# Gate and up as one fp32 product each instead of three products of high and low parts

### Which function is being tuned?

```python
def fp4_quant_dequant(x):            # blocks of 16 along the last dim
    xb = x.reshape(x.shape[:-1] + (x.shape[-1] // 16, 16))
    scale = jnp.maximum(jnp.max(jnp.abs(xb), axis=-1, keepdims=True) / 6.0, 1e-12)
    xn = xb / scale
    q = _GRID[jnp.searchsorted(_MID, jnp.abs(xn))] * jnp.sign(xn) * scale
    return q.reshape(x.shape)

def fp4_linear(x, w):
    return jnp.einsum('bsk,nk->bsn', fp4_quant_dequant(x), fp4_quant_dequant(w))

gate = fp4_linear(x, w_gate)         # x: 296 tokens per core x 256, w: 704 x 256
y = fp4_linear(x, w_up)
h = jax.nn.silu(gate) * y
return fp4_linear(h, w_down)         # w: 256 x 704
```

### Which lines change?

The high and low copies of the gate and up weights and of the tokens become one fp32 copy each. The negative identity, the products with it, the second copies, the padding memsets, their semaphores, and two idle products that kept TensorE busy ahead of the first token subtraction are taken out. The gate and up products take the fp32 copies.

```diff
-        gu_t = [sb(f"gu_t{part}", [P, KC, 2 * INNER], F32R) for part in range(2)]
+        gu_t = sb("gu_t", [P, KC, 2 * INNER])
-        x_dqt = [sb(f"x_dqt{part}", [P, TILES, KC, P], F32R) for part in range(2)]
+        x_dqt = sb("x_dqt", [P, TILES, KC, P])
...
-                nc.scalar.activation(x_dqt[0][:, j, :, 0:n],
-                                     banks[bank][:, 0:KC * P].rearrange("p (k n) -> p k n", k=KC)[:, :, 0:n],
-                                     ACT.Copy).then_inc(s_xhi, 1)
-
-            def x_rest(j):
...
-                act.wait_ge(s_xrest, j + 1)
-                nc.scalar.activation(x_dqt[1][:, j, :, 0:n],
+                nc.scalar.activation(x_dqt[:, j, :, 0:n],
                                      banks[bank][:, 0:KC * P].rearrange("p (k n) -> p k n", k=KC)[:, :, 0:n],
                                      ACT.Copy).then_inc(free[bank], 1)
...
                 for dst, src, w in w_copies(part):
-                    nc.scalar.activation(gu_t[0][:, k, dst:dst + w], banks[bank][:, src:src + w],
-                                         ACT.Copy).then_inc(s_wt, 1)
-
-            def weights_rest(part, k):
...
-                    ins = nc.scalar.activation(gu_t[1][:, k, dst:dst + w], banks[bank][:, src:src + w], ACT.Copy)
+                    ins = nc.scalar.activation(gu_t[:, k, dst:dst + w], banks[bank][:, src:src + w], ACT.Copy)
                 ins.then_inc(free[bank], 1)
...
                 for k in range(KC):
-                    for a, w in ((0, 0), (0, 1), (1, 0)):
-                        last = nc.tensor.matmul(ps[0:n, 0:2 * cn], x_dqt[a][:, j, k, 0:n],
-                                                gu_t[w][:, k, 2 * c0:2 * (c0 + cn)],
-                                                start=(k == a == w == 0), stop=((k, a) == (KC - 1, 1)))
+                    last = nc.tensor.matmul(ps[0:n, 0:2 * cn], x_dqt[:, j, k, 0:n], gu_t[:, k, 2 * c0:2 * (c0 + cn)],
+                                            start=(k == 0), stop=(k == KC - 1))
                 last.then_inc(done, 1)
...
             turn_x(0)
-            keep_busy(2, "dt", 1)
-            leave_x_rest(0)
             turn_down(1)
             turn_down(3)
             gate_up(0, 0)
             gate_up(0, 1)
             turn_x(1)
             gate_up(0, 2)
-            leave_x_rest(1)
```

More of the change, by code:

```diff
@@ L17 @@
 BF16 = mybir.dt.bfloat16
-F32R = mybir.dt.float32r
 ALU = mybir.AluOpType
@@ L155, in build @@
         ident = sb("ident", [P, P])
-        minus = sb("minus", [P, P], F32R)
         pos = sb("pos", [P, C])
@@ L239, in build @@
         s_prep = sem("small_vectors_ready")
-        s_wt = sem("weight_high_part_ready")
-        s_rest = sem("weight_low_part_left")
-        s_minus = sem("negative_identity_ready")
         s_bn1 = [sem(f"ln1_stats_step{j}") for j in range(TILES)]
@@ L252, in build @@
         s_u2 = sem("x_normed")
-        s_pad = sem("x_padded")
-        s_xhi = sem("x_high_part_ready")
-        s_xrest = sem("x_low_part_left")
         s_silu = sem("silu_ready")
@@ L348, in constants @@
                         nc.gpsimd.memset(first[:, k], 0.0).then_inc(s_decay, 1)
-                for j in range(TILES):
-                    pad = x_dqt[0][:, j, :, COUNT[j]:COUNT[j] + 1]
-                    nc.gpsimd.memset(pad.bitcast(F32), 0.0).then_inc(s_pad, 1)
                 pool.wait_ge(s_const, CONSTANTS)
@@ L535, in x_out @@
                 act.wait_ge(full[bank], used + 1)
-                nc.scalar.activation(x_dqt[0][:, j, :, 0:n],
-                                     banks[bank][:, 0:KC * P].rearrange("p (k n) -> p k n", k=KC)[:, :, 0:n],
-                                     ACT.Copy).then_inc(s_xhi, 1)
-            def x_rest(j):
-                n = COUNT[j]
-                bank, used = bank_of("xt", j)
-                act.wait_ge(s_xrest, j + 1)
-                nc.scalar.activation(x_dqt[1][:, j, :, 0:n],
+                nc.scalar.activation(x_dqt[:, j, :, 0:n],
                                      banks[bank][:, 0:KC * P].rearrange("p (k n) -> p k n", k=KC)[:, :, 0:n],
@@ L572, in weights_out @@
                 for dst, src, w in w_copies(part):
-                    nc.scalar.activation(gu_t[0][:, k, dst:dst + w], banks[bank][:, src:src + w],
-                                         ACT.Copy).then_inc(s_wt, 1)
-            def weights_rest(part, k):
-                bank, used = bank_of("wt", part, k)
-                act.wait_ge(s_rest, KC * part + k + 1)
-                for dst, src, w in w_copies(part):
-                    ins = nc.scalar.activation(gu_t[1][:, k, dst:dst + w], banks[bank][:, src:src + w], ACT.Copy)
+                    ins = nc.scalar.activation(gu_t[:, k, dst:dst + w], banks[bank][:, src:src + w], ACT.Copy)
                 ins.then_inc(free[bank], 1)
-            def negative_identity():
-                act.wait_ge(s_const, CONSTANTS)
-                nc.scalar.activation(minus[:, :], ident[:, :], ACT.Copy, scale=-1.0).then_inc(s_minus, 1)
             def silu_table():
@@ L600, in _ @@
             load_vectors()
-            negative_identity()
             decay_tables()
@@ L629, in _ @@
             silu_table()
-            weights_rest(0, 1)
-            weights_rest(1, 0)
-            weights_rest(0, 0)
             weights_out(1, 1)
@@ L637, in _ @@
             weights_out(2, 1)
-            weights_rest(1, 1)
             magnitude(6)
-            weights_rest(2, 0)
             weights_out(3, 0)
-            weights_rest(2, 1)
             weights_out(3, 1)
             x_norm(1)
-            weights_rest(3, 0)
             x_out(0)
             keep_residual(1)
-            weights_rest(3, 1)
-            x_rest(0)
             magnitude(7)
@@ L659, in _ @@
             gate(0, 2)
-            x_rest(1)
             magnitude(9)
@@ L669, in _ @@
             h_out(0, 0)
-            x_rest(2)
             magnitude(12)
@@ L1108, in turn_x @@
                 last.then_inc(done, 1)
[L1110 to L1121, removed]
             def gate_up(j, p):
@@ L1182, in turn_weights @@
                     last.then_inc(done, 1)
[L1184 to L1194, removed]
             def turn_down(n):
@@ L1213, in _ @@
             turn_z(0)
-            leave_rest(0, 0)
-            leave_rest(0, 1)
             keep_busy(5, "wt", 1, 0)
@@ L1225, in _ @@
             project(1, 'k')
-            leave_rest(1, 0)
             project(1, 'v')
             turn_weights(2)
-            leave_rest(1, 1)
             mix_out(1)
-            leave_rest(2, 0)
             turn_weights(3)
-            leave_rest(2, 1)
             mix_out(2)
-            leave_rest(3, 0)
-            leave_rest(3, 1)
             turn_x(0)
-            keep_busy(2, "dt", 1)
-            leave_x_rest(0)
             turn_down(1)
@@ L1251, in _ @@
             gate_up(1, 1)
-            leave_x_rest(2)
             turn_h(0, 0)
```

### What did one profiled run look like?

One profiled execution on the slowest core, in us unless ns is written; L12 is line 12 of the kernel. 1 busy time (PEld: TensorE's weight loads), 2 busy tenths in 40 slices (PEclk: granted clock), 3 DMA queues, 4 the chain that ended last, 5 costly groups with the idle time before them and its releaser, 6 DMA issues. The chain is left out here.

```text
span 77.7 us, 1174 instructions; the slowest of 8 cores (76.2 to 77.7 us)
## 1 busy us (share of the span) xinstructions
PE 62.9 (81%) x332; PEld 50.4 (65%) x332; DVE 59.0 (76%) x158; ACT 44.0 (57%) x128; POOL 45.8 (59%) x82
## 2 busy tenths in 40 slices
PE   0990399999994925899987399799999999999930
PEld 0980377788693914898887297678878578555510
DVE  0085604199999999999999979679999999996020
ACT  4999000019969690485992897996865654333200
POOL 6100049562899998076358699922858998984000
PEclk9999999999999999759999999999999999999996
DMA  0969999998100000000000000000000000020201
GB/s 11 292 153 245 273 318 326 361 315 297 75 0 0 13 0 0 0 8 0 0 0 0 0 0 0 0 0 8 0 0 0 0 0 0 0 59 0 59 0 39
DMA packets 2405, 5.54 MB, mean 71 GB/s; under 512 B 440, under 2 KB 1120, under 8 KB 2272
## 3 DMA queue, kind: packets, MB, share of 16 engines
q1 hardware_dynamic: 2256, 5.47, 23.8%
q10 hardware_dynamic: 144, 0.01, 0.1%
HBM read 5.18 MB, written 0.30 MB: 71 GB/s over the span
## 5 line engine op out<-in xcount | busy, mean ns | idle before, releaser
L1045 PE MATMUL bank<-w_t,patch_t 128*111 128x256 f32 (+1 forms) x36 | 11.0, 468 | 3.2 <-DMA patch_t<-in_patches 3.2
L1138 PE MATMUL bank<-gu_t,x_dqt 128*111 128x512 f32 (+3 forms) x54 | 12.8, 383 | 0.0
L1045 PEld LDWEIGHTS bank<-w_t,patch_t 128*111 128x111 f32 (+1 forms) x36 | 7.5, 212 | 5.9 <-DMA patch_t<-in_patches 3.5
L1138 PEld LDWEIGHTS bank<-gu_t,x_dqt 128*111 128x111 f32 (+1 forms) x54 | 8.4, 164 | 2.3
L1168 PE MATMUL bank<-dn_t,h_dqt 128*111 128x256 f32 (+3 forms) x36 | 9.1, 386 | 0.0
L707 DVE TENSOR_REDUCE bank<-gu_nat 128x48 f32<-128x768 f32 (+1 forms) x4 | 3.5, 890 | 7.0 <-DMA gu_nat<-in_w_gate_up 7.0
L529 ACT ACTIVATE q_abs<-gu_nat 128x768 bf16<-128x768 f32 (+1 forms) x4 | 3.2, 794 | 9.8 <-DVE gu_nat L726 9.8
L1084 PE MATMUL bank<-mixed,att_t 128*128 128x111 f32 (+1 forms) x32 | 5.6, 323 | 3.0 <-DVE mixed L793 2.0
L734 DVE TENSOR_SCALAR q_abs<-q_abs 111x256 bf16<-111x256 bf16 (+5 forms) x15 | 6.9, 459 | 1.2 <-ACT q_abs L529 0.9
L1030 PE MATMUL bank<-ident 128*128 128x128 f32 x30 | 5.7, 360 | 2.0 <-POOL cst L344 2.0
L1084 PEld LDWEIGHTS bank<-mixed,att_t 128*128 128x128 f32 x32 | 4.9, 205 | 3.4 <-issue 3.3
(11 more groups left out here) (107 smaller groups left out, 160.4 us busy)
## 6 DMA issues: line engine op xcount, KB each, us to landing
gu_nat<-in_w_gate_up SPq DMA_DIRECT2D x3, 384.0 KB, 8.4
att_t<-in_w_mix SPq DMA_DIRECT2D x1, 1024.0 KB, 11.6
w_t<-in_w_embed SPq DMA_DIRECT2D x2, 384.0 KB, 6.8
dn_nat<-in_w_down SPq DMA_DIRECT2D x1, 704.0 KB, 12.6
patch_t<-in_patches SPq DMA_DIRECT2D x2, 333.0 KB, 7.9
gu_nat<-in_w_gate_up SPq DMA_DIRECT2D x1, 256.0 KB, 9.2
patch_t<-in_patches SPq DMA_DIRECT2D x1, 222.0 KB, 8.5
out<-res SPq DMA_DIRECT2D x2, 96.0 KB
```

The costliest lines, as they stand in the source:

```text
L1045: nc.tensor.matmul(ps[0:n, 0:C], patch_t[:, at:at + n], w_t[:, c, :], start=(c == 0), stop=False)
L1138: last = nc.tensor.matmul(ps[0:n, 0:2 * cn], x_dqt[a][:, j, k, 0:n], gu_t[w][:, k, 2 * c0:2 * (c0 + cn)], start=(k == a == w == 0), stop=( ...
```

### What were the times without the change?

| | before |
|---|---|
| time, median of 3 runs | 79.73 us (79.47 to 80.31) |
| time of the profiled execution | 79.76 us |
| its span on the slowest core | 77.7 us (cores 76.2 to 77.7) |
| TensorE matmul busy | 62.9 us (81% of the span), 332 instructions |
| VectorE busy | 59.0 us (76%), 158 |
| ScalarE busy | 44.0 us (57%), 128 |
| GpSimd busy | 45.8 us (59%), 82 |
| gate and up products (L1138) | 12.8 us busy, 54 products |

### Faster or slower?

The kernel now needs 3.5% more time.

| | before | after |
|---|---|---|
| time, median | 79.83 us (79.47 to 80.31) | 82.6 us (82.06 to 82.69) |
| ratio after to before | | 1.035, 95% interval 1.0254 to 1.0446 |
| time of the profiled execution | 79.76 us | 82.69 us |
| its span on the slowest core | 77.7 us | 80.8 us (cores 77.9 to 80.8) |
| gate and up products, busy | 12.8 us | 17.8 us (15.15 us on cores 0, 1 and 3) |

The kernel before was run once more beside the change; its median moved from 79.73 to 79.83 us by that. The change made the kernel slower by 2.8 us. Ratios and their intervals leave out executions in which one die ran slower than the other, so a ratio can differ a little from the quotient of two medians.

What follows compares the result with a forecast made beforehand. The prediction took VectorE's quantization to set the pace from about 44 us on, so only its idle time could be gained: about 0.5 + 0.4 = 0.9 us, giving 78.8 us, range 78.0 to 80.0 us.

Steps and rivals of the forecast that it cites:

- an fp32 column costs twice a split one: Gate and up products on TensorE: a 512-column piece was to fall from 1.52 to about 1.02 us.
- a saving of 4 us: TensorE, gate and up: nine cheaper pieces were to save some 4 us, besides the subtractions, little of it on the path.
- VectorE sets the pace: From about 44 us on, quantization keeps VectorE busy 6.46, 7.57 and 7.85 of 8 us; only its idle time can be gained.
- The first gate activation could start 1.8 us earlier: ScalarE: without the first tile's low-part copy, ended at 50.3 us, the activation at 52.06 could start near 50.3.
- the forecast gain: Whole kernel: about 0.5 + 0.4 = 0.9 us, from VectorE's idle time between 44 and 68 us.
- Its second term, 0.4 us: Gain from VectorE's idle time after 52 us, given as 0.43 us to 60 and 0.15 to 68.
- The clock as the way to the other side: Thinner TensorE stream lowers the granted clock, tail products run at half clock, about 82.5 us; slower by over 1% given 0.13.

### Why was the prediction wrong?

The main cause of the loss is the price of the fp32 product. With the products alone exchanged and everything else of the kernel before kept, the time went from 79.74 to 81.6 us, a ratio of 1.023 (1.0177 to 1.0283), with the clock at 1.00 through gate and up on all cores. With everything else of the change made and three split products kept (fp32r products, as before, here of the high parts alone), it was 79.47 us beside 79.86, a ratio of 0.9965 (0.9928 to 1.0002).

**The step that failed: an fp32 column costs twice a split one.** The prediction took eight records of down products, 256 columns each, for eight products, at 0.255 us each, and so priced an fp32 piece of 512 columns at 1.02 us against 1.52 us for six split products. But the page of the kernel before shows two records for each fp32 product: the 54 split products of gate and up (L1138) stand as 54, the 18 fp32 down products (L1168) as 36.

```profile
L1138 PE MATMUL bank<-gu_t,x_dqt 128*111 128x512 f32 (+3 forms) x54 | 12.8, 383 | 0.0
L1168 PE MATMUL bank<-dn_t,h_dqt 128*111 128x256 f32 (+3 forms) x36 | 9.1, 386 | 0.0
```

Read as four products, the same eight records give an estimate of about 2.0 us for a piece, more than the 1.52 us of the split products. Measured at full clock, two pieces took 3.60 us, or 1.80 us each. So one fp32 product, 0.90 us, costs about 3.5 split products of 0.254 us, and not two. Gate and up went from 12.8 to 15.15 us of TensorE at full clock, 2.35 us more, where a saving of 4 us had been forecast.

The Trainium skill, page "FP8 and Floating Point Precision", section "TensorE Precision Notes", says that true fp32 takes four passes through the array (high and low halves of both operands, all four combinations). The trace comes near it if a split product is taken as one pass: 0.90 us for one fp32 product is 3.5 times the 0.254 us of a split product of as many columns.

**VectorE sets the pace: only half the picture before, and undone by the change.** The chain of waits did run on VectorE, but TensorE was as full as VectorE in the kernel before: busy 8.00 and 7.87 of 8 us in the stages from 52 to 68 us, where VectorE was busy 7.57 and 7.85. The prediction left that column out, and TensorE had little room for longer products. VectorE's waits for the gate activations were 0.2 us before, 1.9 us with the fp32 products alone, and 4.0 us on the slowest core after the change. A fourth split product in half of the contraction, 1.9 us more of TensorE, cost 0.9 us of the time: about half was hidden, the rest came through.

**The first gate activation could start 1.8 us earlier: wrong as well.** The prediction had it held back by the low-part copies. With those gone and split products kept, it started at 52.12 us instead of 52.06 on the same core, and gate and up began at 50.44 instead of 50.38, since TensorE turns the down weights ahead of them and waits 0.98 us for GpSimd's dequantization of those. Taking out the low parts was worth 0.4 us by the medians, and that is not clear of no difference; the forecast gain was 0.9 us. (Its second term, 0.4 us, stands for idle times of 0.43 and 0.15 us, which add up to 0.58.)

**The clock as the way to the other side: the mechanism is real, the place was not.** The rival by which a thinner stream lets the clock fall was named for the tail, at about 82.5 us; the tail's clock stayed at 1.00. That 82.5 is near the measured 82.6 is chance: it was given for a place where no clock fell, and without the price of the product. After the change the clock was 0.50 from about 49 to 53 us on three cores and 0.81 from about 61 to 68 us on the four cores of one die, and the slowest core had both: its first two pieces took 5.29 us, where a core at full clock needed 3.60. Cores 0, 1 and 3, without these falls during gate and up, ended at 77.9 to 78.6 us, the others at 79.0 to 80.8. Idle products (whose results nothing uses) in TensorE's gaps ahead of gate and up held the clock at 1.00 from 48 us on and brought 82.6 us down to 81.59. So by the medians about 1 us of the 2.8 goes with the clock, and the rest, 1.7 to 1.9 us, with the product.

One stretch shows the parts core by core, whenever a core came to it: from the start of the first gate and up product to the end of the last down product. Before it took 24.2 us on every core, with the fp32 products alone exchanged 26.0, and with the rest of the change and three split products 23.5 to 23.9. After the change it took 25.5 us on the three cores without a fall in it, 27.2 on the core with the fall to 0.50 alone, 26.7 on the two with 0.81 alone and 28.3 on the two with both. Its last row on core 0, from 49.60 us on without a fall, and on core 5, from 49.32 us on with both:

```profile
73.07 2.04 PE L1109 MATMUL bank<-dn_t,h_dqt 128*74 128x256 f32 x8
75.54 2.04 PE L1109 MATMUL bank<-dn_t,h_dqt 128*74 128x256 f32 x8
```

With the gaps filled it took 25.5 us on every core. So the fp32 product costs 1.9 us by itself and 1.6 to 2.0 with the rest of the change, the removals give back 0.2 to 0.6, and the low clock adds up to 2.7 us on a core. Less than that reaches the time, as the cores come to the stretch at different times (48.6 to 50.3 us after the change). In this one execution the clock is the larger part on the slowest core; the product is the part that every core pays.

What set off the falls after the change is not settled, with one profile of each kernel: with seven split products a piece in place of the fp32 products, one core fell to 0.50 and none to 0.81; with the fp32 products alone exchanged, no core fell during gate and up.

**A much cheaper product did not earn the forecast gain either.** The forecast rested on TensorE time being free to give away. With one split product in place of three the time was 80.96 us, 1.0164 of before (1.0114 to 1.0215): on the slowest core TensorE fell to 4.27 of 8 us busy, the clock to 0.50, and twelve down records that take 2.94 us at full clock took 5.48. Three cores had the low clock through the first down products and took 25.9 us from the first gate and up product to the last down product, beside 24.2 before; the other five, where it fell earlier and came back earlier, took 23.4 to 24.2, so even there the gain was 0.8 us at most. This product is far below the price that the prediction had in mind, so it does not say what a product at that price would do.

### What carries over to other kernels?

Count a product's records against the products of the program before taking a price per product from a row. In this kernel an fp32 product is two records, and three split products (1.52 us for the six of a 512-column piece) are cheaper than one fp32 product (1.80 us for the two of the piece). When two engines are both nearly full, work added to one of them shows in part in the end even though the chain runs on the other. And TensorE time saved is not free: look at the granted clock of every core behind a thinner stream, since the slowest core makes the time.

### What was not expected of the hardware?

The granted clock took three values in these profiles: 1.00, 0.50 and, only in the profile after the change, 0.81, on all four cores of one die at about the same time (61 to 68 us) and on none of the other. The Trainium skill, page "TensorE: Matmul & The Clock Gate", section "Seeing it yourself", describes a peak-current limit that takes a whole die to 13/16 of the clock; 13/16 is 0.81, and that all four cores show it together agrees. No core shows 0.81 in the other seven profiles, the one with the fp32 products alone exchanged among them, so what sets it off here stays open.

The falls to 0.50 differ from core to core under the same program. After the change six cores had the same two idle times ahead of gate and up (0.90 to 0.91 and 0.97 to 0.98 us): cores 2, 4 and 5 fell to 0.50 behind them, cores 0, 6 and 7 did not. Cores 1 and 3 had run at 0.50 just before, from about 45 to 48 us, and did not fall again.
